# Bias, row sums and sign sums from GpSimd to VectorE, query rows from VectorE to ScalarE, in a cross-attention and binarised FFN kernel

**Profile.** How to read it: one execution, slowest core, us unless ns; L and a number is a source line. 1 busy time by engine, 2 the same in 40 slices (tenths; PEclk the granted TensorE clock), 3 DMA queues, 4 the chain that set the end, 5 groups by cost and what they waited for, 6 DMA issues and landing times. The chain is left out here.

```text
span 1069.7 us, 14506 instructions
## 1 busy us (share of the span) xinstructions
PE 962.0 (90%) x5329; PEld 473.1 (44%) x5329; DVE 919.8 (86%) x1191; ACT 503.8 (47%) x563; POOL 459.9 (43%) x360
## 2 busy tenths in 40 slices
PE   2678989994988899979989999979989999999998
PEld 2444544451444345443445445443445445454443
DVE  6989979899989989868888989869888989898774
ACT  4997850541645363443636363543636364542220
POOL 1115434645252543536542453536541453645340
PEclk9679989998999999989999999989999999999999
DMA  9877644764786688947887698956887596966363
GB/s 324 235 207 230 145 105 78 212 138 118 128 212 146 133 209 181 232 79 167 172 220 150 134 221 178 229 87 152 182 212 161 125 231 138 221 134 138 79 138 98
DMA packets 365141, 178.67 MB, mean 167 GB/s; under 512 B 353424, under 2 KB 353424, under 8 KB 354448
## 3 DMA queue, kind: packets, MB, share of 16 engines
q1 hardware_dynamic: 365072, 177.76, 70.9%
HBM read 55.58 MB, written 33.55 MB: 83 GB/s over the span
## 5 line engine op out<-in xcount | busy, mean ns | idle before, releaser
L1918 PE MATMUL y_ps<-wsign,ring_a 128*128 128x512 fp8e4 x1792 | 409.4, 383 | 6.5 <-DVE snap_a L1340 6.3
L1918 PEld LDWEIGHTS y_ps<-wsign,ring_a 128*128 128x128 f16 x1792 | 175.3, 99 | 222.2 <-issue 13.3
L1918 PE MATMUL y_ps<-spare,ring_a 128*128 128x512 fp8e4 x896 | 204.7, 383 | 16.2 <-ACT snap_b L950 16.2
L642 POOL TENSOR_TENSOR xr<-xr,bias_b 128x2048 f32<-128x2048 f32 x32 | 151.0, 4731 | 7.0 <-ACT xn_b L862 4.4
L1918 PEld LDWEIGHTS y_ps<-spare,ring_a 128*128 128x128 f16 x896 | 87.7, 99 | 123.3 <-issue 22.5
L1309 DVE SCALAR_TENSOR_TENSOR xr<-c_ps,coef,xr 128x512 f32<-128x512 f32 x128 | 95.6, 746 | 43.0 <-PE c_ps L1866 42.0
L1234 DVE TENSOR_TENSOR natural<-xn_a,natural 128x1024 f16<-128x1024 f32 x78 | 94.3, 1220 | 26.1 <-ACT natural L825 25.9
L825 ACT ACTIVATE natural<-xn_a 128x1024 f16<-128x1024 f32 x76 | 78.8, 1051 | 46.8 <-POOL xn_a L660 20.6
L1918 PE MATMUL y_ps<-sg,ring_a 128*128 128x512 fp8e4 x448 | 99.4, 379 | 0.0
L1866 PE MATMUL c_ps<-kd,pt 128*128 128x512 f16 x256 | 79.9, 395 | 21.6 <-DVE xr L1309 17.2
L830 ACT ACTIVATE natural<-xr,nm,r 128x1024 f16<-128x1024 f32 x66 | 80.4, 1236 | 30.8 <-POOL nm L634 18.2
(11 more groups left out here) (114 smaller groups left out, 1238.9 us busy)
## 6 DMA issues: line engine op xcount, KB each, us to landing
xr<-in_x_dram SPq DMA_DIRECT2D x32, 1024.0 KB, 5.8
out_dram<-xr SPq DMA_DIRECT2D x30, 1024.0 KB, 4.7
spare<-n_L_ffn_weight_real_dram SPq DMA_DIRECT2D x8, 1024.0 KB, 6.1
ctx_f<-in_ctx_dram SPq DMA_DIRECT2D x8, 512.0 KB, 6.7
xr<-n_L_ffn_weight_real_dram SPq DMA_DIRECT2D x4, 1024.0 KB, 6.2
ctx_f<-n_L_ffn_weight_real_dram SPq DMA_DIRECT2D x4, 1024.0 KB, 6.8
out_dram<-xr SPq DMA_DIRECT2D x8, 256.0 KB, 2.2
ring_a<-natural SPq DMA_TRANSPOSE x102, 4.5
```

Source lines behind the costliest of these rows:

```text
L642: nc.gpsimd.tensor_tensor(xr[:, r, :], xr[:, r, :], bias_b[:, :], ALU.add).then_inc(x1b_set, 1)
L1918: last = nc.tensor.matmul(y_ps[:, BANKS[j] + n, :], ring_a[:, slot_a(p, j), part, k, :], RIGHT[j][:, k, chunk(n)], start=(first and k == 0 ...
```

**Old kernel.**

| what | value |
|---|---|
| time, median of three | 1073.44 us |
| profiled execution: time, span | 1071.58 us, 1069.7 us |
| TensorE busy | 962.0 us (90%) |
| VectorE busy | 919.8 us (86%) |
| ScalarE busy | 503.8 us (47%) |
| GpSimd busy | 459.9 us (43%) |
| mean granted TensorE clock | 0.963 |
| bias addition on GpSimd (L642), 128x2048 f32 | 32 of 4731 ns |
| S1 to S4 on GpSimd, 128x1024 f32 | 14 each, of 2346 to 2673 ns |
| t1 and n4 on GpSimd (L673, L680), 128x4096 fp8 | 2 each, of 7476 and 7468 ns |
| t2 on VectorE (L1441), 128x4096 fp8 | 2 of 4420 ns |
| f32 addition L1354 on VectorE, at 956.41 us of the timeline | 0.69 us |
| f32 product L1351 (`snap_a`) on VectorE | 56 of 1139 ns |
| `prob` L1295 on VectorE, at 947.55 us of the timeline | 0.19 us |
| query high part from `xr` on ScalarE (L830) | 66 of 1236 ns |
| high part from f32 rows `xn_a` on ScalarE (L825) | 76 of 1051 ns |

**Task.**

```python
def binarize_weight(W):
    alpha = jnp.mean(jnp.abs(W), axis=1, keepdims=True)
    return alpha * jnp.sign(W)

# x (4, 1024, 2048), ctx (4, 64, 2048), weight (2048, 2048), bias (2048), all f32
q = layernorm(x)
a = jnp.einsum('bqd,bkd->bqk', q, ctx)
c = jnp.einsum('bqk,bkd->bqd', softmax(a), ctx)
x = x + jnp.tanh(g_xattn) * c
f = jnp.einsum('bsi,oi->bso', layernorm(x), binarize_weight(weight)) + bias
x = x + jnp.tanh(g_ffn) * f
```

**Change tried.** The bias addition, the sums S1 to S4, t1 and n4 are issued by VectorE with the same shapes. From the fifth tile on (`ROWS_DVE = 4`), the f32 query rows `xn_q` are made by ScalarE with an Identity activation, and the high part is then copied out of `xn_q` rather than made from `xr`. GpSimd keeps the one-column scales and the maximum over keys. The order of every engine's list, of `NAT` and of `TURNS` is another; TensorE's matmuls are the same in number and form.

```diff
+        ROWS_DVE = 4
...
# gpsimd -> vector, the same operations
-            def add_bias(u):
-                pool.wait_ge(xn2_set, u + 1)
...
-                nc.gpsimd.tensor_tensor(xr[:, r, :], xr[:, r, :], bias_b[:, :], ALU.add).then_inc(x1b_set, 1)
...
+            def add_bias(u):
+                dve.wait_ge(xn2_set, u + 1)
...
+                nc.vector.tensor_tensor(xr[:, r, :], xr[:, r, :], bias_b[:, :], ALU.add).then_inc(x1b_set, 1)
+
+            def make_s3(p):
+                dve.wait_ge(xn2_set, PLAIN + 2 * p + 2)
+                dve.wait_ge(low_set, nat("A11", p) + 1)
+                nc.vector.tensor_tensor(rows_a("S3"), rows_a("A11"), xn_b[:, half(0)], ALU.subtract).then_inc(s_set, 1)
...
+            def make_t1(n):
...
+                nc.vector.tensor_tensor(t1[:, :, cols], b12[:, :, cols], b11[:, :, cols], ALU.subtract,
+                                        saturate=False).then_inc(t1_set, 1)
...
# scalar
             def direct_high_q(u, h):
                 act.wait_ge(nm1_set, u + 1)
                 if u >= DVE_LN1:
                     act.wait_ge(sq1_set, u - DVE_LN1 + 1)
-                direct_high("q", u, h, r1, nm1)
+                if u < ROWS_DVE:
+                    direct_high("q", u, h, r1, nm1)
+                else:
+                    act.wait_ge(low_set, nat("q", u, 0) + 1 if h else nat("q", u - 1, 1) + 1)
+                    nc.scalar.activation(xn_q[:, :], xr[:, u % RX, half(h)], ACT.Identity, bias=nm1[:, :],
+                                         scale=r1[:, :]).then_inc(xn1_set, 1)
+                    act.wait_ge(xn1_set, 2 * u + h + 1)
+                    high("q", u, h, xn_q[:, :])
...
# vector
             def low_q(u, h):
-                rows_q(u, h)
+                if u < ROWS_DVE:
+                    rows_q(u, h)
...
# vector's list of a regular pair, after
+                        attention(f - 1, 3)
+                        add_bias(f - 2)
+                    low_a(p, "S4")
                     finish_pair(p, "C11", 1)
                     if more:
+                        add_bias(f - 1)
+                        low_a(p + 1, "A11")
...
+                        make_s3(p + 1)
                     if later:
                         low_q(f + 1, 0)
+                    if more:
+                        make_s1(p + 1)
```

More of the change, by code:

```diff
@@ L524, in _ @@
                     turn_a(p, "A22")
+                    load_x(f + 1)
                     turn_a(p, "S4")
+                    turn_q(f, 0)
+                    turn_q(f, 1)
+                    turn_a(p + 1, "A11")
+                    turn_keys(KEYS_PERIOD[p])
+                    turn_a(p + 1, "A12")
+                    store(f - 4)
+                    turn_a(p + 1, "S3")
+                    load_x(f + 2)
+                elif p - 1 in KEYS_PERIOD:
+                    turn_q(f - 1, 0)
+                    turn_a(p, "S2")
+                    turn_q(f - 1, 1)
+                    store(f - 5)
+                    turn_a(p, "S1")
                     load_x(f + 1)
+                    turn_q(f, 0)
                     turn_q(f, 1)
-                    turn_q(f, 0)
-                    turn_keys(KEYS_PERIOD[p])
+                    turn_a(p, "A22")
+                    turn_a(p, "S4")
+                    turn_q(f + 1, 0)
+                    turn_q(f + 1, 1)
                     turn_a(p + 1, "A11")
@@ L567, in _ @@
                     if more:
[L568 to L571, removed]
+                        turn_a(p + 1, "A12")
                         store(f - 4)
                         turn_a(p + 1, "S3")
-                        turn_a(p + 1, "A12")
                     if f + 2 < NT:
@@ L787, in _ @@
                         mean_1(f)
+                        rstd1(f)
                     if more:
@@ L950, in snapshot @@
                 nc.scalar.copy(snap_b[:, n, :], y_ps[:, n, :]).then_inc(snap_set, 1)
+            high_keys(0)
             direct_high_q(0, 0)
+            direct_high_q(0, 1)
+            take_keys(0)
             tanh_gates()
-            direct_high_q(0, 1)
-            high_keys(0)
+            take_keys(1)
+            sign(0)
             take_q(0, 0)
-            sign(0)
-            take_keys(0)
-            sum_abs(0)
+            direct_high_q(1, 0)
             take_q(0, 1)
-            direct_high_q(1, 0)
-            take_keys(1)
             direct_high_q(1, 1)
             sign(1)
+            sum_abs(0)
+            exp(0)
+            take_w(0)
+            copy_pt(0)
             sum_abs(1)
             sign(2)
-            take_w(0)
+            take_w(1)
             direct_high_q(2, 0)
-            take_w(1)
+            sign(3)
             direct_high_q(2, 1)
-            exp(0)
-            sign(3)
-            copy_pt(0)
             sign(4)
+            take_w(2)
+            exp(1)
             sum_abs(3)
-            exp(1)
-            take_w(2)
+            direct_high_x1(0, 0)
             sum_rows1(3)
+            take_w(3)
             copy_pt(1)
+            direct_high_x1(0, 1)
             square_rows1(3)
-            take_w(3)
-            direct_high_x1(0, 0)
-            sign(5)
-            direct_high_q(3, 0)
             sum_abs(4)
             take_x1(0, 0)
-            direct_high_x1(0, 1)
+            direct_high_q(3, 0)
             direct_high_q(3, 1)
+            take_x1(0, 1)
+            exp(2)
+            sign(5)
+            normalise2(1)
+            copy_pt(2)
+            high_x1(1, 0)
             take_w(4)
@@ L991, in _ @@
             take_w(5)
-            exp(2)
-            normalise2(1)
-            take_x1(0, 1)
-            high_x1(1, 0)
+            high_x1(1, 1)
+            sum_abs(6)
+            take_w(6)
             sign(7)
-            take_w(6)
-            copy_pt(2)
-            high_x1(1, 1)
+            sum_abs(7)
+            take_w(7)
             sum_rows1(4)
-            take_w(7)
-            sum_abs(6)
             sign(8)
-            sum_abs(7)
+            exp(3)
+            normalise2(2)
             square_rows1(4)
+            high_x1(2, 0)
             take_w(8)
+            high_x1(2, 1)
             sign(9)
@@ L1149, in _ @@
                     sum_rows1(f)
+                    copy_first(p, 0)
+                    high_a(p, "S1")
+                    square_rows1(f)
+                    direct_high_q(f, 0)
+                    direct_high_q(f, 1)
+                    copy_first(p, 1)
+                    exp(f - 1)
+                    copy_pt(f - 1)
+                    high_a(p, "A22")
+                    normalise2(f - 2)
+                    sum_rows1(f + 1)
+                    snapshot(p, 0)
+                    square_rows1(f + 1)
+                    copy_third(p, 0)
+                    high_a(p, "S4")
+                    direct_high_q(f + 1, 0)
+                    exp(f)
+                    snapshot(p, 1)
+                    copy_third(p, 1)
+                    direct_high_q(f + 1, 1)
+                    normalise2(f - 1)
+                    high_a(p + 1, "A11")
+                    copy_pt(f)
+                    high_a(p + 1, "S3")
+                    high_a(p + 1, "A12")
+                    exp(f + 1)
+                    high_a(p + 1, "S2")
+                    copy_pt(f + 1)
+                else:
+                    high_a(p, "S1")
                     high_a(p, "A22")
                     copy_first(p, 0)
-                    square_rows1(f)
+                    if later:
+                        sum_rows1(f)
+                        square_rows1(f)
+                        direct_high_q(f, 0)
                     copy_first(p, 1)
-                    direct_high_q(f, 0)
-                    direct_high_q(f, 1)
-                    exp(f - 1)
-                    copy_pt(f - 1)
-                    sum_rows1(f + 1)
-                    high_a(p, "S1")
-                    square_rows1(f + 1)
-                    high_a(p, "S4")
+                    if more:
+                        normalise2(f - 2)
+                    if later:
+                        direct_high_q(f, 1)
+                        sum_rows1(f + 1)
+                    high_a(p, "S4")
+                    if later:
+                        square_rows1(f + 1)
+                    if more:
+                        normalise2(f - 1)
+                        high_a(p + 1, "A11")
                     snapshot(p, 0)
@@ L1433, in scale_bias, with make_s1, make_s2, make_s4 @@
                 nc.vector.tensor_scalar(bias_b[:, :], bias_b[:, :], tanh_g[:, 1:2], None, ALU.mult).then_inc(bias_set, 1)
+            def add_bias(u):
+                dve.wait_ge(xn2_set, u + 1)
+                if u == 0:
+                    dve.wait_ge(high_set, nat("x1", 0, 1) + 1)
+                    dve.wait_ge(bias_set, 1)
+                r = u % RX
+                nc.vector.tensor_tensor(xr[:, r, :], xr[:, r, :], bias_b[:, :], ALU.add).then_inc(x1b_set, 1)
[3 more added lines that the diff above has]
```

(254 more changed lines are left out.)

655 lines of the change are left out of this document (249 added, 406 removed), and 16 rows, old and new, of tables (NAT, TURNS).

**Predicted.** TensorE was taken to bound the regular stretches, with VectorE close behind and staying near 900 us busy. About a tenth of TensorE's 108 us idle time, 11 us, was to come back: 1062 us, range 1045 to 1080.

**Effect.** Run time went down by 3.4%.

The kernel after takes 1035.53 us (median of 4 runs, 1034.59 to 1039.11), the kernel before beside it 1072.46 us. The ratio is 0.9661, with a 95% interval of 0.9632 to 0.9690: 36.9 us fewer.

A forecast was written before the change was run, and what follows sets the result against it.

The forecast's parts named there:

- the side: Whole kernel: chance 0.60 for faster by over 0.3%, 0.14 for within 0.3%, 0.26 for slower.
- TensorE sets the pace in the regular stretches and loses at key switches: Between key switches TensorE is busy 98.6 of 100 us, VectorE 90.5; in a stretch with a switch TensorE falls to 91.9.
- VectorE gains 113 us of work and gets 134 us of stretching back: On VectorE: 113 us net more work, about 134 us of stretching beside GpSimd returned; busy time stays near 900 us.
- A tenth of TensorE's idle time comes back: Whole kernel: of about 108 us TensorE idle, about a tenth returns, 11 us.
- The stretching: VectorE operations beside long GpSimd ones last to their end: excess 34 us in L1354, 25 `prob`, 25 L1351, some 50 elsewhere.
- The one-column scales of the layer norms no longer queue behind long operations on GpSimd: In GpSimd's list: one-column scales no longer queue behind 9 us of bias additions.
- The way to the other side: ScalarE, 59 us more, waits with single `xn_q`, delaying PSUM copies: one microsecond in each of 14 pairs, 1088 us; slower 0.26.

**Why the prediction had the side right and the size wrong.**

The main cause: with the long operations off GpSimd, and lists laid out for that, TensorE waits less for VectorE and ScalarE. Its idle time falls from 107.7 to 77.9 us, mostly in waits for ScalarE's copy `snap_b` out of PSUM (16.2 to 0.7 us), for the attention step (17.2 to 6.9) and for VectorE's `snap_a` (6.3 to 0.7). The same matmuls are busy for 6.9 us less, about half of it, by an estimate from the stretches at either clock level, because fewer ran at the lower granted clock (0.963 to 0.968 in the mean). Neither half of the change does it alone: the new orders with the work left on GpSimd took 1158.7 us, the work moved into the old orders 1152.6 us, both together 1035.5 us, from 1072.5 us. That holds for these lists; others for either half were not tried.

- **TensorE sets the pace in the regular stretches and loses at key switches.** Right. A regular 100 us had 98.6 us of matmuls before and has 99.3 after; the window from 480 to 580 us rose from 91.9 to 98.5. Of the 8.1 us idle there before, 3.8 were one wait for a stretched `prob`, though, and not the switch.
- **VectorE gains 113 us of work and gets 134 us of stretching back, so that it stays near 900 us.** Right. The row sums cost 68.2 us, the bias additions 72.7, t1 and n4 17.6, and query rows 46.9 fewer: a net 111.6. The operations that both kernels have in the same number are 133.5 us shorter in sum, almost the 134 forecast. (Consecutive operations overlap a little in the trace, so that these sums do not add up exactly to the busy times of 919.8 and 888.9 us.)
- **A tenth of TensorE's idle time comes back, 11 us.** This is the step that failed. 29.8 of 107.7 us came back, over a quarter, and the 6.9 us of shorter busy time were not in the sum. The tenth was drawn from no row. The list of TensorE's waits, read one by one, would have shown more to gain: five waits of 26.2 us together for a `prob` behind stretched operations, the longest of 11.2 us behind n4 and a bias addition, and 6.5 and 5.5 us for copies held up behind GpSimd's key maximum. It would not have shown the price: waits for `prob` of 8.5, 5.8, 3.5 and 3.5 us behind the moved operations came in the place of the five, so that this sum only fell from 29.1 to 27.4 us. The net gain came from the other waits.
- **The stretching was treated as a matter of VectorE's total only.** Its total moved by 3%, and does not decide: with query rows put back on VectorE it was busy for 931.0 us, 11 us more than in the kernel before, in a kernel of 1044.5 us. What counts is where a stretched operation stands. Additions on GpSimd that nothing reads, put beside the new kernel, cost 164 us, and raised TensorE's waits for `prob` from 27.4 to 105.6 us. With t1 and n4 alone moved, in the old orders, a wait of 11.2 us fell to 3.5 and the kernel gained 4.1 us.
- **The one-column scales of the layer norms no longer queue behind long operations on GpSimd.** Right in kind, and it reached farther than forecast: the maximum over keys, another short operation in that list, holds GpSimd for about 15 us. In the kernel before, moving it behind the bias additions only turned 6.5 and 5.5 us of wait into two of 8.1 us (1079.3 us). In the kernel after, moving it back to the old place cost 4.5 us (1040.1 us), little more than the spread of the runs, and put 4.3 us of waits for `snap_b` back.
- **The way to the other side: ScalarE, waiting for the single buffer `xn_q` of query rows, holds up copies that TensorE waits for.** It did not decide in the new orders, where query rows on ScalarE are worth 9 us. In the old orders they cost 20 us (1152.6 against 1132.6 us), so the move has a price there that the new orders avoid; that the price runs through `xn_q` was not traced. The forecast named this risk and missed the larger one, which was the moved operations in front of the attention steps: 60 us in the old orders.

What stays open is how the 37 us divide between stretching and the queue on GpSimd. The run with the additions that nothing reads has both, and its size belongs to lists that leave no room for them. Whether still another order would have saved the old division of work was not tried either.

**What to carry to other kernels.**

Before pricing a move between two engines by their totals, take each long wait of the limiting engine and follow its chain: if the engine that gives up work stands in it, by stretching a neighbour or by a queue, that wait can come back. Then look at what the moved work puts in front of the same step: here 26.2 us of waits behind stretched operations went, and 21.3 us behind moved ones came. A long operation moved to another engine has to be placed anew, behind the steps that the limiting engine waits for; moved work in old lists lost 80 us here, and new lists without the move some 85. An operation with a hidden cost in its list, such as the key maximum, wants a place where its engine is idle for all of that cost.

**What the runs showed of the hardware.**

- A VectorE operation of some forms that meets a long GpSimd one lasts until about the end of that one, however small it is: `prob`, 64 elements, 0.19 us alone, took 7.36 us beside a 7.46 us operation. Forms with two SBUF operands were stretched, and some with one too: `prob`, f32 to f16, and the 128x128 f32 form `snap_b<-ones,abs_sum` (891 ns in the mean before, 274 after); those with one operand in PSUM were not (L1309 746 ns before and 747 after, L1348 680 and 682), nor the statistics (694 in both). The Trainium skill, "GPSIMD Engine Reference", section 1 "Specifications", has GpSimd's SBUF interfaces shared with VectorE, in contention with instructions in a 2-port mode or with two SBUF inputs. The trace agrees for the two-operand forms; which mode `prob` runs in, no run here shows.
- It works the other way too: in the kernel before, a one-column operation on GpSimd (L623, 0.19 us in the median) that started at 515.29 us, 0.2 us behind a VectorE operation of 2.35 us with two SBUF operands (L1394), took 2.19 us and ended with it.
- The maximum over partitions on GpSimd holds its list for 6.0 to 8.5 us before its 0.4 to 1.0 us in the kernel before, and for 7.2 to 7.6 us behind them (7.0 and 7.6 with the maximum put early in the kernel after).
- The bias addition took 4.73 us on GpSimd, beside a VectorE that was busy for 86% of the span, and 2.27 us on VectorE, a ratio of 2.1.
